# The sum of the two state halves is formed on GpSimd, and GpSimd's long operations are split

**Profiler page.** One profiled execution on the slowest core, in us unless ns is written; L12 is line 12 of the kernel. 1 busy time (PEld: TensorE's weight loads), 2 busy tenths in 40 slices (PEclk: granted clock), 3 DMA queues, 4 the chain that ended last, 5 costly groups with the idle time before them and its releaser, 6 DMA issues.

```text
span 987.5 us, 35948 instructions
## 1 busy us (share of the span) xinstructions
PE 931.7 (94%) x11796; PEld 757.0 (77%) x11796; DVE 775.4 (79%) x4842; ACT 537.4 (54%) x3074; POOL 366.8 (37%) x869
## 2 busy tenths in 40 slices
PE   3599999999999999999999999999999999999998
PEld 3587778777787878788777778787878788887776
DVE  3646778888898989888888889898989887876553
ACT  3433445456565655565656566565656565544344
POOL 2622222434434353526253434344343424121232
PEclk9799999999999999999999999999999999999999
DMA  8000000000000000000000000000000000000000
GB/s 238 6 1 4 2 6 2 6 2 3 8 3 8 2 8 2 8 2 9 3 2 8 2 8 2 8 3 8 3 7 3 5 3 4 3 6 2 5 2 6
DMA packets 12297, 10.18 MB, mean 10 GB/s; under 512 B 2032, under 2 KB 11088, under 8 KB 12112
## 3 DMA queue, kind: packets, MB, share of 16 engines
q1 hardware_dynamic: 12112, 7.89, 2.8%
HBM read 6.84 MB, written 1.05 MB: 8 GB/s over the span
## 4 chain that ended last, share of the span: by engine, by line
PE 77%; DVE 11%; issue 5%; ACT 4%; SPq 2%; POOL 1%; DMA 0%; DVEq 0%; POOLq 0%; ACTq 0%
PE gu L981 30%; PE dn L1003 23%; PE zb L1027 21%; DVE hist L865 7%; ACT feed L670 4%; DVE feed L891 2%; DVE hidden L842 1%; PE zb L912 1%; PE zb L918 1%; SPq L415 1%; PE zb L931 1%; DMA bo<-b_out 0%; SPq L428 0%; DVE st_fa L797 0%; PE zb L945 0%
## 5 line engine op out<-in xcount | busy, mean ns | idle before, releaser
L670 ACT ACTIVATE feed<-zb 128x4 f32<-128x4 f32 x2048 | 286.5, 178 | 391.9 <-PE zb L1027 386.4
L981 PE MATMUL gu<-xs,w_hi 128*128 128x256 f16 (+3 forms) x2160 | 427.2, 269 | 10.3 <-DVE w_lo L833 4.9
L865 DVE TENSOR_TENSOR_SCAN hist<-coef,feed 128x24 f16<-128x24 f32 x2048 | 341.5, 204 | 120.4 <-ACT feed L670 73.0
L1003 PE MATMUL dn<-wd,hidden 128*128 128x128 f32 (+1 forms) x2028 | 392.8, 290 | 12.0 <-DVE hidden L842 9.6
L1027 PE MATMUL zb<-hist,wh_hi 128*128 128x2 f16 x4096 | 341.5, 169 | 22.8 <-DVE hist L865 10.8
L1027 PEld LDWEIGHTS zb<-hist,wh_hi 128*128 128x128 f16 x4096 | 259.4, 96 | 134.5 <-DVE hist L865 95.3
L1003 PEld LDWEIGHTS dn<-wd,hidden 128*128 128x128 f32 (+1 forms) x2028 | 293.1, 191 | 54.8 <-DVE hidden L842 33.2
L981 PE MATMUL gu<-xs,w_lo 128*128 128x256 f16 (+3 forms) x1080 | 287.6, 269 | 0.0
L1027 PE MATMUL zb<-hist,wh_lo 128*128 128x2 f16 x2048 | 271.6, 164 | 0.0
L842 DVE SCALAR_TENSOR_TENSOR hidden<-gu,silu 128x128 f32<-128x128 f32 (+1 forms) x864 | 237.5, 275 | 41.9 <-ACT silu L681 41.5
L891 DVE TENSOR_TENSOR feed<-hist 128x16 f32<-128x16 f16 (+1 forms) x1099 | 202.7, 184 | 30.9 <-issue 1.8
(11 more groups left out here) (129 smaller groups left out, 541.5 us busy)
## 6 DMA issues: line engine op xcount, KB each, us to landing
w<-expert_gate SPq DMA_DIRECT2D x4, 352.0 KB, 6.5
w<-expert_up SPq DMA_DIRECT2D x4, 352.0 KB, 7.2
x<-x SPq DMA_DIRECT2D x32, 32.0 KB, 2.1
wd<-expert_down SPq DMA_DIRECT2D x4, 256.0 KB, 6.4
out<-acc_b SPq DMA_DIRECT2D x32, 32.0 KB, 1.8
wd<-expert_down SPq DMA_DIRECT2D x2, 192.0 KB, 7.7
wi<-w_in SPq DMA_DIRECT2D x1, 256.0 KB, 6.7
w<-shared_gate SPq DMA_DIRECT2D x1, 176.0 KB, 2.5
```

What stands on the lines that cost most here:

```text
L670: act.activation(c_slots, z.unsqueeze(2).to_broadcast([P, SEQS, 2]), ACT.Tanh, scale=1.0 / Z_SCALE).then_inc(c_ready[l], 1)
L865: dve.tensor_tensor_scan(out=hist[:, place(g, l):place(g, l) + STATE], data0=at_step(coef[l][d % 2], t), data1=feed[g % 2][:, l].rearrange ...
L981: mm = pe.matmul(dst, part[g][:, r], src[:, low, c], start=(g == 0 and p == 0), stop=(p == last), skip_group_check=True)
L1003: mm = pe.matmul(dn[win.parity(w + e)][:, cols[h]], hidden[win.parity(w + j)][0:n, cols[h]], wd[0:n, j, :], start=(ch == 0 and h == first) ...
```

**Starting point.**

- median of 3: 988.9 us (988.72 to 989.84)
- profiled execution: 989.57 us, span 987.5 us, granted TensorE clock 0.99
- busy, whole span: PE 931.7 us (94%), DVE 775.4 (79%), ACT 537.4 (54%), POOL 366.8 (37%)
- busy, 300 to 450 us: PE 146.31 of 150, DVE 130.77, ACT 90.39, POOL 62.21
- additions into `feed` (L891) that start in 300 to 600 us: 365, 188 ns mean
- VectorE idle ahead of scans, 150 to 850 us, until ScalarE's tanh was there: 35.0 us, 136 times
- TensorE weight loads of `zb` idle until a scan was done, 150 to 850 us: 65.6 us, 273 times
- `acc_a` addition on GpSimd, 128 x 128 f32: 473 ns mean, x128

**Reference program.**

```python
def step(h, uv_t):                       # 1024 steps, 2 layers, 2 sequences
    u_t, v_t = uv_t
    gate = sigmoid(u_t)
    cand = tanh(v_t + h @ W_h.T + b_h)
    h_new = gate * cand + (1.0 - gate) * h
    y = h_new @ W_out.T + b_out
    return h_new, y

x = x + 0.5 * ffn(layernorm(x))          # shared expert + the best 2 of 8
x = x + attn(layernorm(x))               # the recurrence, layer 0 then layer 1, each with a residual
x = x + 0.5 * ffn(layernorm(x))

# routing inside ffn
probs = softmax(xf @ gate_w.T)
topw, topi = top_k(probs, 2)
topw = topw / (topw.sum(-1, keepdims=True) + 1e-20)
```

**Patch.** The addition into `feed` moves from VectorE's stream, where it stood at the end of a step's first half behind the multiplications and whatever else was placed there, to GpSimd's, at the head of the same half step. The `exps` power of 8 columns is split into four of 2 columns, at four half steps. Epsilon additions and the powers behind them get half steps of their own, and so do the parts of `mix`.

```diff
@@ -68,6 +68,7 @@
 Z_SCALE = H_SCALE * W_SCALE
 GATE_FLOOR = -1.0 + 2.0 ** -24
 PIECES = 8
+EXP_PIECES = 4
 
 
 
@@ -76,21 +77,23 @@
 AT_IN1 = dict(stats_x=1, moments_x=2, y=10, gate0=26, gate1=27,
               inverse0=28, inverse1=36, inverse2=44, inverse3=45, inverse4=58, inverse5=62,
               inverse6=66, inverse7=69,
-              rstd_x=3, rstd_y=4, biased=12, saved=40,
+              eps_x=3, rstd_x=4, var_y=6, rstd_y=8, biased=12, saved=40,
               turned=17, project_v=21, project_b=21, project_u=23, normed=14, affine=18, gate_tanh=24)
 AT_IN2 = dict(read_out=31, y=31, stats_y=32, moments_y=34, normed=40, gate0=51, inverse0=52, gate1=61,
               inverse1=65, inverse2=74, inverse3=75, inverse4=80, inverse5=86, inverse6=90, inverse7=104,
-              biased=33, rstd_y=35,
+              biased=33, eps_y=35, rstd_y=36,
               turned=43, project_v=47, project_b=47, project_u=49, affine=44, gate_tanh=50)
 AT_JOIN = dict(read_out=55, x=55)
 AT_FFN = dict(
     a=dict(stats=72, moments=76, normed=84, low=103, top_logit=99, total=108, inv_total=111,
            top_probs=115, top_index=116, inv_pair=122,
-           rstd=77, exps=100, probs=112, pair=116, mix=123,
+           eps=77, rstd=78, shifted=100, exps0=101, exps1=102, exps2=104, exps3=106, probs=112, pair=116,
+           weights=123, first=124, second=126, mix=127,
            turned=87, logits=93, high=88, full=89, logits_copied=96),
     b=dict(stats=56, moments=57, normed=70, low=79, top_logit=83, total=93, inv_total=94,
            top_probs=98, top_index=100, inv_pair=107,
-           rstd=58, exps=84, probs=95, pair=99, mix=108,
+           eps=58, rstd=60, shifted=84, exps0=85, exps1=86, exps2=88, exps3=90, probs=95, pair=99,
+           weights=108, first=110, second=112, mix=113,
            turned=73, logits=79, high=74, full=75, logits_copied=82))
 
 IN1 = dict(
@@ -108,7 +111,8 @@
 FFN_IN = dict(
     dve=["stats", "moments", "normed", "top_logit", "total", "inv_total", "top_probs",
          "top_index", "inv_pair"],
-    pool=["eps", "rstd", "shifted", "exps", "probs", "pair", "guarded", "weights", "index_f",
+    pool=["eps", "rstd", "shifted", *(f"exps{n}" for n in range(EXP_PIECES)), "probs", "pair", "guarded",
+          "weights", "index_f",
           "first", "second", "mix"],
     pe=["turned", "logits"],
     act=["high", "full", "logits_copied"])
@@ -484,24 +488,33 @@
                     pool.memset(hidden[q][:, cols["b"]], 0.0).then_inc(consts_pool, 1)
                     pool.memset(xs[q][:, :, cols["b"]], 0.0).then_inc(consts_pool, 1)
 
-            def rstd(win, stg, name, d, moments, suffix=""):
+            def guard(win, stg, name, d, moments):
 
                 pool.wait_ge(stg.sem["dve"], stg.past(win, "dve", moments, d))
                 pool.tensor_scalar(ve[name][:], mv[name][:, 1:2], EPS, None, ALU.add).then_inc(stg.sem["pool"], 1)
+
+            def rstd(win, stg, name, d, suffix=""):
+
                 pool.wait_ge(stg.sem["pool"], stg.past(win, "pool", "eps" + suffix, d))
                 pool.tensor_tensor(rs[name][:], ve[name][:], minus_half[:], ALU.pow).then_inc(stg.sem["pool"], 1)
 
             def route(win, h, k, d, q):
 
                 stg, r, at = ffn_in[h], rt[h], AT_FFN[h]
+                if k == at["eps"]:
+                    guard(win, stg, "f" + h, d, "moments")
                 if k == at["rstd"]:
-                    rstd(win, stg, "f" + h, d, "moments")
-                if k == at["exps"]:
+                    rstd(win, stg, "f" + h, d)
+                if k == at["shifted"]:
                     pool.wait_ge(stg.sem["dve"], stg.past(win, "dve", "top_logit", d))
                     pool.tensor_scalar(r["shifted"][:], r["logits"][:], r["top"][:, 0:1], None,
                                        ALU.subtract).then_inc(stg.sem["pool"], 1)
-                    pool.wait_ge(stg.sem["pool"], stg.past(win, "pool", "shifted", d))
-                    pool.tensor_tensor(r["exps"][:], euler[:], r["shifted"][:], ALU.pow).then_inc(stg.sem["pool"], 1)
+                for n in range(EXP_PIECES):
+                    if k == at[f"exps{n}"]:
+                        part = slice(n * EXPERTS // EXP_PIECES, (n + 1) * EXPERTS // EXP_PIECES)
+                        pool.wait_ge(stg.sem["pool"], stg.past(win, "pool", "shifted", d))
+                        pool.tensor_tensor(r["exps"][:, part], euler[:, part], r["shifted"][:, part], ALU.pow)\
+                            .then_inc(stg.sem["pool"], 1)
                 if k == at["probs"]:
                     pool.wait_ge(stg.sem["dve"], stg.past(win, "dve", "inv_total", d))
                     pool.tensor_scalar(r["probs"][:], r["exps"][:], r["inv"][:], None, ALU.mult).then_inc(stg.sem["pool"], 1)
@@ -510,15 +523,17 @@
                     pool.tensor_tensor(r["pair"][:], r["ptop"][:, 0:1], r["ptop"][:, 1:2], ALU.add).then_inc(stg.sem["pool"], 1)
                     pool.wait_ge(stg.sem["pool"], stg.past(win, "pool", "pair", d))
                     pool.tensor_scalar(r["guarded"][:], r["pair"][:], GUARD, None, ALU.add).then_inc(stg.sem["pool"], 1)
-                if k == at["mix"]:
+                if k == at["weights"]:
                     pool.wait_ge(stg.sem["dve"], stg.past(win, "dve", "inv_pair", d))
                     pool.tensor_scalar(r["weights"][:], r["ptop"][:, 0:2], r["ipair"][:], 0.5,
                                        ALU.mult, ALU.mult).then_inc(stg.sem["pool"], 1)
                     pool.tensor_copy(r["index_f"][:], r["index"][:, 0:2]).then_inc(stg.sem["pool"], 1)
-                    pool.wait_ge(stg.sem["pool"], stg.past(win, "pool", "index_f", d))
-                    for n, name in enumerate(("first", "second")):
+                for n, name in enumerate(("first", "second")):
+                    if k == at[name]:
+                        pool.wait_ge(stg.sem["pool"], stg.past(win, "pool", "index_f", d))
                         pool.tensor_scalar(r[name][:], experts[:], r["index_f"][:, n:n + 1],
                                            r["weights"][:, n:n + 1], ALU.is_equal, ALU.mult).then_inc(stg.sem["pool"], 1)
+                if k == at["mix"]:
                     pool.wait_ge(stg.sem["pool"], stg.past(win, "pool", "second", d))
                     pool.tensor_tensor(comb[h][q][:], r["first"][:], r["second"][:], ALU.add).then_inc(stg.sem["pool"], 1)
 
@@ -540,14 +555,17 @@
             def in_1(win, k, d):
 
                 at = AT_IN1
+                if k == at["eps_x"]:
+                    guard(win, in1, "x", d, "moments_x")
                 if k == at["rstd_x"]:
-                    rstd(win, in1, "x", d, "moments_x", "_x")
-                if k == at["rstd_y"]:
+                    rstd(win, in1, "x", d, "_x")
+                if k == at["var_y"]:
                     pool.wait_ge(in1.sem["pool"], in1.past(win, "pool", "rstd_x", d))
                     pool.tensor_scalar(mv["y0"][:, 1:2], mv["x"][:, 1:2], rs["x"][:, 0:1], rs["x"][:, 0:1],
                                        ALU.mult, ALU.mult).then_inc(in1.sem["pool"], 1)
                     pool.wait_ge(in1.sem["pool"], in1.past(win, "pool", "var_y", d))
                     pool.tensor_scalar(ve["y0"][:], mv["y0"][:, 1:2], EPS, None, ALU.add).then_inc(in1.sem["pool"], 1)
+                if k == at["rstd_y"]:
                     pool.wait_ge(in1.sem["pool"], in1.past(win, "pool", "eps_y", d))
                     pool.tensor_tensor(rs["y0"][:], ve["y0"][:], minus_half[:], ALU.pow).then_inc(in1.sem["pool"], 1)
                 if k == at["biased"]:
@@ -566,11 +584,26 @@
                     pool.wait_ge(in1.sem["pool"], in1.past(win, "pool", "saved", d))
                     pool.wait_ge(join.sem["dve"], join.past(win, "dve", "x", d - 2))
                     pool.tensor_tensor(y1b[win.parity(d)][:], y1[:], x1[win.parity(d)][:], ALU.add).then_inc(in2.sem["pool"], 1)
+                if k == at["eps_y"]:
+                    guard(win, in2, "y1", d, "moments_y")
                 if k == at["rstd_y"]:
-                    rstd(win, in2, "y1", d, "moments_y", "_y")
+                    rstd(win, in2, "y1", d, "_y")
+
+            def feed_next(g):
+
+                on = [l for l in range(LAYERS) if layer_step(g + 1, l)]
+                for l in reversed(on):
+                    if layer_step(g, l):
+                        pool.wait_ge(h_ready[l], h_count(g, l) + 1)
+                if on:
+                    h_slots = feed[(g + 1) % 2][:, on[0]:on[-1] + 1, :, 0:SLOTS:SLOTS // COPIES]
+                    pool.tensor_tensor(h_slots, states(g, on, HI), states(g, on, LO), ALU.add).then_inc(fed, 1)
 
             def window(win):
                 for k in range(HALVES):
+                    g = rnn_slot(win, k)
+                    if g is not None:
+                        feed_next(g)
                     if win.static == -1:
                         if k == 0:
                             pool.wait_ge(w_loaded, 16 * 12)
```

(11 more changed lines are left out.)

**Outcome.** The kernel now needs 3.4% more time.

The changed kernel takes 1022.65 us (1022.0 to 1023.78, 4 runs) against 989.37 us before: a ratio of 1.0337, 95% interval 1.0319 to 1.0355, so 33 us slower. 985 us was forecast, 1,004 us was the end of the range.

The account below looks back on a forecast made before the run. The prediction took TensorE's products and the loop of product, tanh and scan to set the pace in turn. From 987.5 us, -14 for relief and +10 for exps pieces gave 985 us, 8 times in 10 between 970 and 1004 us.

Parts of the forecast that it names:

- The relief of VectorE: Addition into feed off VectorE: 184 ns less per step, 20 us of it on the chain, some 14 us expected back.
- An addition of some 0.23 us on GpSimd, just in time in ordinary steps: Addition into feed on GpSimd: 230 ns, 0.4 us with hand-overs, against 0.43 us between scan pairs in a fast step.
- The pieces of exps: Two-column powers on GpSimd: 0.6 to 0.74 us each, making the sum 0.3 us late for each of 32 sets, 10 us.
- The prediction's own other side: Exps pieces hold the addition 0.7 us per set, 22 us, hand-overs cost 0.02 us per fast step: about 1,001 us; slower 0.39.
- Also behind an addition of 0.47 us: In ordinary steps GpSimd's sum is just in time even when an addition of 0.47 us stands ahead of it.
- Powers of one column just fit: One-column powers on GpSimd, 582 ns each and now in steps of their own, just fit beside the addition.
- The sum: Whole kernel: -14 us of relief and +10 us of lateness at the exps pieces make -4 us, 985 us.

**Why the prediction was wrong.**

**What made the kernel slower.** GpSimd works its queue in order, and the sum that the next scans need now stands in that queue among GpSimd's own operations. In the changed kernel the scans stood idle 87.4 us for the sum; before, they never waited for another engine's sum. Of these waits 31.7 us stand directly behind a piece of exps and 35.6 directly behind an addition of the experts. With GpSimd's powers made products, its additions of the experts cut to 16 of 128 columns and the move kept, the kernel took 958.5 us instead of 1022.65; the same cheapening with the addition on VectorE gave only 18.1 us (992.3 to 974.2). The difference, 46 us, is what the meeting of the addition with GpSimd's own work costs. Against it stand 15.8 us of relief of VectorE, and the splitting and spreading by itself costs 2.7 us (992.3 against 989.65). The three add up to the 33.0 us between 989.65 and 1022.65 because all are differences of the same times: they divide the loss and don't check it.

**The relief of VectorE: right in size, by another way.** The prediction gave back 14 of the 20 us that the addition had on the chain, since TensorE takes over soon. 15.8 us (good to about 1 us) were measured between two kernels that differ in the place of the addition alone, both with a GpSimd that does little. But in the one of these with the addition on VectorE it has 0% of the chain, so the share on the chain isn't what came back, and that the two sizes agree is in part luck. The gain comes in steps that were long: five steps of a window (64 steps) that lasted 0.93 to 0.99 us before last 0.76 to 0.87 us in the changed kernel. Others that lasted 0.74 became longer. Which wait goes in those five steps stays open.

**An addition of some 0.23 us on GpSimd, just in time in ordinary steps: right.** It took 223 ns. With GpSimd's powers and the experts' additions made cheap, the addition into `feed` still made in every step, GpSimd has 0% of the chain. A step of 0.74 us stays one of 0.74 us in the changed kernel wherever nothing else is in the queue.

**The pieces of exps: right mechanism, term mis-sized.** The exponential of the routing, cut into four powers of 2 columns, was to hand the sum over late by 0.3 us per set of four, 10 us in all. Making the pieces products gave back 24.1 us, 0.75 us per set. Their duration was in the range named, 0.71 us for 0.6 to 0.74. The error was in the room: the prediction took the mean step of 0.82 us for each of the four. For the FFN behind the recurrence nearly all of the loss is in the first step, where sum, subtraction and piece stand in one step that lasted 0.74 us before and lasts 1.25 us on the mean; the three behind it last 0.84 to 0.86 us, and lasted 0.78 to 0.88 before. The prediction's own other side, 0.7 us per set and 22 us in all, had this size, though its total of 1,001 us also holds about 4 us for hand-overs that it doesn't work out.

**"Also behind an addition of 0.47 us": this step failed.** The prediction fitted 0.4 us of addition and hand-overs and 0.47 us of accumulation (an addition of 128x128, one of the experts' sum) into an ordinary step, and so put the 288 additions of the experts at nothing. Cutting them to an eighth of their columns, with the pieces of exps already made products, gave 35.7 us (998.6 to 962.9), the largest single part. One such addition alone in a step does fit: of the 82 waits for the sum directly behind one, only 2 have nothing else in that step's queue. In the other 80 a power of one column (41 waits, 21.7 us), one of the operations that mix the two experts' weights or a piece of exps stands in the same step ahead of it. The prediction took each of these operations alone and found that it fits; two in one step don't. With the cut, the waits of the scans for the sum fell from 51.5 to 27.5 us.

The cut also shortened the scans, whose busy time fell from 356.4 to 333.7 us, since scans are slower beside a wide addition. Over 110 to 840 us of the changed kernel (pairs taken from the timeline), 341 pairs of scans with nothing on GpSimd beside them take 0.313 us on the mean, 159 beside one of its 128x128 additions 0.431 us. But little of this comes from the move. The kernel before has such pairs too (144, 0.423 us on the mean, median 0.350), the scans' busy time was 348.4 us with the addition on VectorE and all else as changed, against 353.2 in the changed kernel, and with the addition on VectorE the cheapening shortened it to 332.1 us as well. How the 35.7 us divide wasn't separated exactly: all cheapening together gives 18.1 us with the addition on VectorE, so if the additions gave all of that, some 17.6 of the 35.7 us are still due to the move.

The Trainium skill, SBUF — State Buffer, section Who interferes with whom, says: "A DVE instruction with two SBUF inputs contends with a GpSimd instruction that reads SBUF". By that rule these scans and additions collide, and the trace agrees for the wide additions: 0.431 against 0.313 us. It doesn't for the powers, which read SBUF as well: 0.313 us beside pieces of exps and 0.310 beside powers of one column. The same section calls the ports that the two share "an exclusive lock"; here the pair that started 0.14 us into an addition of 0.46 us took 0.47 us, where waiting for the addition's end and then running would make 0.63 us (an estimate from these rows), so the measurement is milder than the rule.

**Powers of one column just fit: right only where they stand alone.** Making them products gave 4.4 us (962.9 to 958.5, good to about 1 us), but with the additions of the experts already short. At full width, power and addition in one step make the scans wait 21.7 us, as said above.

**The sum.** -14 + 10 was forecast; measured by parts it is -15.8 for the relief, +2.7 for the splitting, and +46 for the collisions. Of these the forecast had counted the exps alone, at 10 us where 24.1 came back.

**What to carry to other kernels.**

A short operation on a serial loop costs on a shared, in-order engine what stands in front of it, not what it takes: before moving it, write down for each step what else that engine does, and compare step by step with that step's own length, not with the mean. Add up all that stands in one step: operations that fit one by one don't fit two at a time. When two engines are seen to slow each other, look for the same pairs in the kernel before, as they may have been there already. And to price the relief by itself, empty the receiving engine and run both placements: one emptied run alone would have doubled it here.

**What was not expected of the hardware.**

- Scans on VectorE beside a 128x128 addition on GpSimd take 0.431 us a pair instead of 0.313. Beside GpSimd's powers they don't: 0.313 us beside pieces of exps (88 pairs), 0.310 us beside powers of one column (65 pairs).
- A power of 2 columns takes 0.71 us, of 8 columns 1.68 us, and a product of 2 columns 0.20 us: cut into four, the same power takes 2.8 us of GpSimd instead of 1.7. It seems to pay all the same when something waits in the queue: with the addition on GpSimd the kernel took 1022.65 us with all splitting and spreading and 1097.74 without, part of which may be the lower granted clock (0.957 to 0.966 for about 0.99).
- With the operations unsplit and the addition on GpSimd, the granted TensorE clock was 0.97 in 110 to 850 us and 0.95 in 850 to 950 us, while TensorE was busy 89% of these stretches; in the changed kernel it was 1.00 in both, with TensorE busy 95 and 96%.
